# A three-layer graph kernel: selections between the opening tables, another schedule of the counts, a later clear, and two copies on ACT

## The edit

- `JOBS`: steps 0 to 19 carry no job. From step 20 to 223 every step carries one, a `weights` job each third step. Then `counts` jobs sit on 4 of 5 steps, to step 100 of the second layer; on 3 of 5 to its step 220; and on 1 of 3 to the end. Before, the first layer had 2 of 3 throughout (from step 0, the `weights` jobs on the others until step 202) and the second layer 3 of 5. Both place 215 `counts` jobs in the first layer and 176 in the second.
- The second count buffer's ten clears on ACT move from the opening to steps 40, 48, ..., 112.
- DVE makes 24 selections instead of 8 ahead of the loop, spread between the opening's table operations, and the bias operations come behind `hot_keys`. PE waits for the bias at its first products, not ahead of its first step.
- The hot tiles' dense product takes one block every second step instead of every step, 20 steps later. The check of the index ranges (`verdict`) goes from step 20 to step 60.
- Two of the five DVE operations of `split` (the copy of `v_nm` and the high part of y) go to ACT, and `split` is taken one step later.

```diff
-VERDICT = 20
+VERDICT = 60
+START = 20
+FED = 24
@@ JOBS
-for s in range(STEPS):
-    if s < TILES - HOT:
-        if s % 3 == 1:
-            if s // 3 < HOT:
-                JOBS[s] = "weights", s // 3
-            continue
-        free.append(s)
-    elif (s - (TILES - HOT)) % 5 not in (0, 2):
+for s in range(START, STEPS):
+    later = s - (TILES - HOT)
+    if s < START + 3 * HOT and (s - START) % 3 == 1:
+        JOBS[s] = "weights", (s - START) // 3
+    elif s < START + 3 * HOT or (s % 5 if later < 100 else later % 5 not in (0, 2) if later < 220 else later % 3 == 0):
         free.append(s)
@@ dense product, clears
-DENSE_FROM = HOT + 3 * HOT + 4
-LATE_CHUNK = DENSE_FROM + BLOCKS + 4
+DENSE_FROM = HOT + START + 3 * HOT + 4
+LATE_CHUNK = DENSE_FROM + 2 * BLOCKS + 4
-CLEAR_AT = {}
+CLEAR_AT = {START + 20 + 8 * n: (1, n) for n in range(CLEAR_PARTS)}
@@ ACT
-            for n in range(CLEAR_PARTS):
-                clear_counts(1, n)
+            def first_part(c):
+                act.wait_ge(s_yv, c + 1)
+                S.copy(v_nm[:, c, :], YV[:, FEAT:2 * FEAT])
+                S.copy(yall[:, c, 0:FEAT], YV[:, 0:FEAT]).then_inc(s_high, 1)
+                            if layer == 1 and t == CLOSE[j] + 9 + n:
+                                first_part(c)
@@ DVE
-            for step in range(LEAD):
-                select(step)
+            feed(4)                    # then the tables, with feed(1) between them:
...
                                            # iota16, srcmod, ckey, hot_keys, bias3, off_i
...
+            feed(FED - fed[0])
-                dve.wait_ge(s_yv, c + 1)
+                dve.wait_ge(s_high, c + 1)
-                V.tensor_copy(v_nm[:, c, :], YV[:, FEAT:2 * FEAT])
-                link(V.tensor_copy(high, YV[:, 0:FEAT]))
-                        if step + LEAD < STEPS:
+                        if FED <= step + LEAD < STEPS:
                             select(step + LEAD)
-                                if t == CLOSE[j] + 9 + CHUNKS[j].index(c):
+                                if t == CLOSE[j] + 10 + CHUNKS[j].index(c):
                                     split(c)
@@ PE
+                    if at == 0:
+                        pe.wait_ge(s_bias, 1)
-            pe.wait_ge(s_bias, 1)
-                if layer == 0 and DENSE_FROM <= t < DENSE_FROM + BLOCKS:
-                    add_dense(0, t - DENSE_FROM)
+                if layer == 0 and 0 <= t - DENSE_FROM < 2 * BLOCKS and (t - DENSE_FROM) % 2 == 0:
+                    add_dense(0, (t - DENSE_FROM) // 2)
```

More of the change, by code:

```diff
@@ L120 @@
 JOB_OF = {JOBS[s]: i for s, i in JOB_AT.items()}
-DENSE_FROM = HOT + 3 * HOT + 4
-DENSE_LATE = 3
-LATE_CHUNK = DENSE_FROM + BLOCKS + 4
+DENSE_FROM = HOT + START + 3 * HOT + 4
+LATE_CHUNK = DENSE_FROM + 2 * BLOCKS + 4
 ORDER1 = [c for j in range(BANKS) if CLOSE[j] + 2 < LATE_CHUNK for c in CHUNKS[j] if c]
@@ L149, in ring_pieces @@
     return out
-CLEAR_AT = {}
+CLEAR_AT = {START + 20 + 8 * n: (1, n) for n in range(CLEAR_PARTS)}
+assert START + 20 + 8 * CLEAR_PARTS < COUNT_STEPS[FIRST[1]]
 for k in range(2, REGIONS):
@@ L157 @@
     assert COUNT_STEPS[END[k - 2] - 1] + 18 + 2 * CLEAR_PARTS + 2 < COUNT_STEPS[FIRST[k]]
+assert len(CLEAR_AT) == CLEAR_PARTS * (REGIONS - 1)
 def build(nc, x, x_rows, srcs, dsts, types, weights, w1, root1, b1, w2, root2, b2, w3, b3, out):
@@ L289, in build @@
         s_dense, s_hot_sum = sem("s_dense"), sem("s_hot_sum")
+        s_high = sem("s_high")
         s_um, s_cmm, s_cadd, s_cst = sem("s_um"), sem("s_cmm"), sem("s_cadd"), sem("s_cst")
@@ L665, in select, with feed @@
                                 ALU.is_equal, ALU.mult).then_inc(s_sel, 1)
-            for step in range(LEAD):
-                select(step)
+            fed = [0]
+            def feed(n):
+                for _ in range(n):
+                    select(fed[0])
+                    fed[0] += 1
+            feed(4)
+            V.tensor_copy(iota16[:, 0:BANK], iota[:, :])
+            link(V.tensor_scalar_add(iota16[:, BANK:BLOCKS * WIN], iota[:, 0:BLOCKS * WIN - BANK], float(BANK)))
+            feed(1)
+            link(V.tensor_tensor(at_least[:, :], at_least[:, :], capped[:, :], ALU.not_equal))
+            link(V.reduce_max(bad[:, 0:1], at_least[:, :], axis=AX.X))
+            feed(1)
+            link(V.tensor_single_scalar(dst_i[:, :], src_i[:, :], P - 1, ALU.bitwise_and))
+            link(V.tensor_copy(srcmod[:, :], dst_i[:, :]))
+            link(V.tensor_single_scalar(dst_i[:, :], src_i[:, :], P.bit_length() - 1, ALU.logical_shift_right))
+            feed(1)
+            for n, span in enumerate(sorted(set(SPAN))):
+                same = slice(SPAN.index(span) * GROUP, (SPAN.index(span) + SPAN.count(span)) * GROUP)
+                link(V.scalar_tensor_tensor(ckey[:, same], dst_i[:, same], float(span), rel_f[:, same],
+                                            ALU.mult, ALU.add))
+                if n % 5 == 4:
+                    feed(1)
+            link(V.tensor_scalar_add(final_key, ckey[:, TILES - 1:TILES], float(SPAN[-1] * BLOCKS)))
+            link(V.tensor_tensor(final_key, final_key, real[:, :], ALU.mult))
+            link(V.tensor_scalar_add(ckey[:, TILES - 1:TILES], final_key, -float(SPAN[-1] * BLOCKS)))
+            feed(1)
+            link(V.scalar_tensor_tensor(hot_keys, ckey[:, 0:HOT], float(RELS), typ_i[:, 0:HOT], ALU.mult, ALU.add))
+            link(V.tensor_copy(rounded, w12[:, 0:HOT]))
+            link(V.tensor_copy(hot_w[:, 0, :], rounded))
+            feed(1)
+            link(V.tensor_tensor(hot_w[:, 2, :], w12[:, 0:HOT], hot_w[:, 0, :], ALU.subtract))
+            link(V.tensor_copy(rounded, hot_w[:, 2, :]))
+            link(V.tensor_copy(hot_w[:, 1, :], rounded))
+            V.tensor_tensor(hot_w[:, 2, :], hot_w[:, 2, :], hot_w[:, 1, :], ALU.subtract).then_inc(s_hot_keys, 1)
+            feed(1)
             dve.wait_ge(s_ld_w, 96)
@@ L709, in _ @@
                                      None, ALU.min))
+                if k % 2:
+                    feed(1)
             link(V.tensor_scalar(within[:, 0:HOT], base_row[:, 0:HOT], float(RELS), 0.0, ALU.mult, ALU.max))
```

## The program it belongs to

```python
ew = (edge_weight - edge_weight.min()) / (edge_weight.max() - edge_weight.min() + 1e-08)
def conv(x, W, root, b):                       # a relation r for each edge, 4 relations
    m = sum(where(edge_type == r, x[src] @ W[r], 0) for r in range(4)) * ew
    return segment_sum(m, dst) + x @ root + b
h  = conv(relu(conv(x, W1, root1, b1)), W2, root2, b2)
x2 = layernorm(x + h)
e  = concat(x2[src], x2[dst]) @ W + b          # third layer
out = layernorm(x2 + sigmoid(segment_sum(e, dst)) + softplus(x2))
```

## The kernel as it stood

| | us |
|---|---|
| median of three runs | 1025.38 |
| the profiled execution, its own time | 1023.04 |
| its span in the trace | 1021.2 |
| PE busy | 736.7 (72%) |
| DVE busy | 716.3 (70%) |
| POOL busy | 614.2 (60%) |
| ACT busy | 545.2 (53%) |

### Its profile

One profiled execution on the slowest core, in us unless ns is written; L12 is line 12 of the kernel. 1 busy time (PEld: TensorE's weight loads), 2 busy tenths in 40 slices (PEclk: granted clock), 3 DMA queues, 4 the chain that ended last, 5 costly groups with the idle time before them and its releaser, 6 DMA issues.

```text
span 1021.2 us, 16616 instructions
## 1 busy us (share of the span) xinstructions
PE 736.7 (72%) x4120; PEld 517.8 (51%) x4120; DVE 716.3 (70%) x2412; ACT 545.2 (53%) x1398; POOL 614.2 (60%) x650
## 2 busy tenths in 40 slices
PE   4276776677789767697856775576665767889996
PEld 1255544455666545565545554454443545665553
DVE  7777778888877756608676787786767787755545
ACT  9988889888845448514424843257322333233121
POOL 6377777777777777457777777777644565500000
PEclk9967899999999778787766779677785787899999
DMA  6022222222222262111126212342111111109931
GB/s 174 25 54 53 61 57 60 58 63 60 63 64 70 63 224 70 40 41 52 53 55 213 55 53 52 108 159 53 48 33 34 42 42 36 42 2 219 222 79 29
DMA packets 92414, 76.16 MB, mean 75 GB/s; under 512 B 59979, under 2 KB 81214, under 8 KB 92318
## 3 DMA queue, kind: packets, MB, share of 16 engines
q0 software_dynamic: 20672, 42.38, 15.6%
q1 hardware_dynamic: 71358, 32.25, 12.9%
q10 hardware_dynamic: 288, 0.40, 0.1%
HBM read 59.45 MB, written 15.53 MB: 73 GB/s over the span
## 4 chain that ended last, share of the span: by engine, by line
PE 39%; DVE 21%; ACT 21%; issue 12%; POOL 2%; DVEq 2%; DMA 2%; ACTq 0%
PE ps L1229 10%; DVE counts L783 10%; ACT away L436 6%; PE ps L1142 6%; PE ps L1062 5%; ACT hot_src L439 5%; ACT counts L417 4%; ACT scratch L445 4%; DVE sel L664 3%; DVE hot_dst L746 3%; PE ps L1067 3%; PE ps L1140 2%; POOL msg L402 2%; PE ps L1078 2%; PE ps L1111 2%
## 5 line engine op out<-in xcount | busy, mean ns | idle before, releaser
L402 POOL DMA_INDIRECT msg<-h_rows,src_i x323 | 306.7, 950 | 162.7 <-issue 86.8
L402 POOL DMA_INDIRECT msg<-in_x_rows,src_i x323 | 307.3, 951 | 114.4 <-issue 89.6
L783 DVE TENSOR_TENSOR counts<-ps,counts 128x288 f32 (+17 forms) x483 | 230.8, 478 | 179.6 <-PE ps L1078 91.9
L1062 PE MATMUL ps<-sel,msg 128*128 128x96 f32 x1292 | 283.2, 310 | 8.1 <-DMA msg<-in_x_rows,src_i 3.3
L1062 PEld LDWEIGHTS ps<-sel,msg 128*128 128x128 f32 x1292 | 239.4, 231 | 67.6 <-issue 39.5
L436 ACT ACTIVATE away<-iota,srcmod 128x128 f16<-128x128 f16 x459 | 183.0, 399 | 87.7 <-PE ps L1078 59.6
L1067 PE MATMUL ps<-zeros 128*128 128x256 bf16 x646 | 203.0, 314 | 22.2 <-issue 12.9
L664 DVE TENSOR_SCALAR sel<-iota,key,w 128x96 f32<-128x96 f32 x646 | 208.4, 347 | 14.1
L1078 PE MATMUL ps<-hot_dst,hot_src 128*128 128x300 bf16 (+16 forms) x340 | 113.9, 335 | 60.4 <-DVE counts L783 40.5
L439 ACT ACTIVATE hot_src<-away 128x128 bf16<-128x128 f16 x459 | 142.0, 309 | 14.5
L746 DVE TENSOR_SCALAR hot_dst<-iota,ckey 128x600 bf16<-128x600 f16 (+17 forms) x391 | 126.6, 324 | 0.0
(11 more groups left out here) (173 smaller groups left out, 601.7 us busy)
## 6 DMA issues: line engine op xcount, KB each, us to landing
counts_dram<-counts SPq DMA_DIRECT2D x3, 4000.0 KB
counts<-counts_dram SPq DMA_DIRECT2D x15, 800.0 KB, 6.6
msg<-in_x_rows,src_i POOLq DMA_INDIRECT x323, 2.5
msg<-h_rows,src_i POOLq DMA_INDIRECT x323, 2.5
nodes_t<-in_x SPq DMA_DIRECT2D x25, 64.0 KB
h_rows<-h_nm SPq DMA_DIRECT2D x25, 64.0 KB
out_y<-h_nm SPq DMA_DIRECT2D x24, 64.0 KB
wall<-in_w SPq DMA_DIRECT2D x2, 256.0 KB, 3.9
```

Of the source, the lines that this page charges most:

```text
L402: pool.indirect_dma_start(msg[:, step % MSGS, :], None, rows, bass.IndirectOffsetOnAxis(src_i[:, t:t + 1], 0))\
L783: ins = V.tensor_tensor(place, found.rearrange("p (b d) -> p b d", d=span), place, ALU.add)
L1062: T.matmul(ps[:, bass.ds(column, COLS)], msg[:, step % MSGS, :], sel[:, step % SELS, :], start=False, stop=False, skip_group_check=True).t ...
```

## Timing with the edit

Faster: a run takes 1.1% less time than it did.

The changed kernel takes 1013.34 us, the median of four runs (1012.22 to 1014.79), against 1024.35 us for the kernel before beside it (1022.47 to 1027.04): a ratio of 0.9889, 95% interval 0.9853 to 0.9925, faster by 11.0 us. The profiled execution's span is 1012.9 us against 1021.2 us.

A forecast was written before the change was run, and what follows sets the result against it. The prediction took the opening as bound by ACT, whose clears delay the first job. It summed 8 us (first layer), 5 us (second layer, net) and 2 us (copies) to 15 us, so 1010 us, range 995 to 1024.

The forecast's parts named there:

- 7 us from the second with the two copies: Second layer: net 5 us from laying the counts earlier, plus 2 us for two copies DVE loses per chunk.
- I count 8 us for the first layer: First layer: 24 us of early progress, less about 3 us later start and 10 to 15 us clears, counted as 8.
- The prediction's reading of the opening: Opening: ACT's clears (15.34 us) delay the first job to 43.00 us; PE waits, POOL loses 13.01 us, which should go.
- the 20 steps that were to be done by the first job: Opening: PE runs 20 steps without a job before the first job at some 46 us, about 24 us of progress.
- The clears were priced about right: First layer, steps 40 to 112: the moved clears return on an already busy ACT and cost 10 to 15 us.
- The cap by the gathers' own gain of 13 us: First layer: POOL, which issues the gathers, limits the opening's gain to its own 13 us.
- The second layer's terms: Second layer: 28 us saved over the last 70 steps, about 15 us lost over the first 100, about 8 mid-layer; net 5.
- The saving: Second layer's end, where products are wide: fewer jobs over the last 70 steps may save 0.4 us each, 28 us.
- The two copies were put at 2 us: The two copies that DVE loses per chunk: 2 us more gained.
- The strongest way to the other side: Middle of both layers: denser counts make it DVE-bound, costing 30 us against 23 won, about 1032 us; slower overall 0.10.

## Review

### Why the prediction was right, and why its terms were not

The prediction was 1010 us (995 to 1024), and 1013.34 us was measured. It is right in its direction and its size, by a sum in which one term failed and the others were too small. It forecast 8 us from the first layer and 7 us from the second with the two copies; in the two profiled executions the first layer lost 2.6 us (the second began at 459.7 instead of 457.1 us) and the second layer won 11.3 us (433.4 instead of 444.7 us). That these errors nearly cancel is luck.

**The main cause of the gain** is the second layer's schedule of the count jobs. It moves 20 of the 176 jobs from the last hundred steps, where a product fills both banks and PE stood 36.9 us waiting for DVE's additions (3.3 us after the change), to the first hundred. With that part alone undone the kernel took 1023.89 us, so by the times it is worth 10.5 of the 11.0 us. The two copies moved from DVE to ACT are worth 5.8 us (1019.09 us without them), and the clears of the second count buffer, put among the first layer's jobs, cost 4.7 us (1008.69 us with them back in the opening). 10.5 + 5.8 - 4.7 is 11.6 us, close to the measured 11.0: little is left for the rest of the change. Each share is known to a few us only, since executions with the same second layer differ by up to 5.8 us in it. Both halves confirm the sum: schedule and copies alone take 1008.66 us, 16.7 us faster than the kernel before; everything else alone takes 1030.27 us, 4.9 us slower.

**The step that failed** is "I count 8 us for the first layer": the layer's last step came 3.1 us later. The prediction's reading of the opening was right in the main: the gathers' stall of 13.01 us went away, and step 20 started 17.0 us earlier (some 21 us were forecast). But the 20 steps that were to be done by the first job, at 46 us, were ten; the job began at 41.2 us, and PE stood 10.76 us until ACT, held by the bias, read the first bank. The clears were priced about right: 10 to 15 us, and between steps 20 and 120 the lead fell by 15.3 us. With the clears back in the opening these hundred steps took 115.8 instead of 130.0 us.

What was wrong is that the remainder was carried to the layer's end. With the clears back step 224 started at 295.3 us, 14.6 us ahead of the kernel before, and still the last step of the layer came only 1.1 us ahead of it (430.6 against 431.7 us). On the way, from step 224 to 276, that run lost 2.3 us: PE was close behind the gathers (the latest one issued was two to five steps ahead, and a gather takes 2.5 us to land), which come every 1.25 us. From step 276 to 322 it took 72.4 us, the changed kernel 72.2 us and the kernel before 61.2 us. The cap by the gathers' own gain of 13 us was named in the prediction, but not that the layer's end was set by the chain of PE, DVE and ACT: in the changed kernel the last gather of the layer is issued ten microseconds earlier (411.4 against 421.3 us), and the last step is 3.1 us later. In those 46 steps PE's wait for DVE's additions rose from 6.2 to 15.9 us (16.3 us with the clears back), some 10 of the 11 us. Why that wait grew was not shown apart: 4 `counts` jobs in 5 steps instead of 2 in 3, the product of chunk 0 at step 282 and a 4 MB store all lie there; the store lies mostly there in the kernel before too.

**The second layer's terms** were named rightly, and their mechanism held. Forecast were 15 us given back over the first 100 steps, 8 us over the middle, 28 us saved at the end; the traces show 20.5 us (143.4 against 122.9 us), 10.8 us (181.2 against 170.4) and 42.6 us (108.8 against 151.4). The two copies are in these figures too; against the run with the even schedule, which has the copies on ACT as well, they are 23.3, 12.4 and 41.0 us. The saving was mis-sized because it was put at 0.4 us for each of 70 steps: 20 jobs fewer saved 2.1 us each. PE's wait for the addition of a wide product fell from 36.9 to 3.3 us in that stretch, and it is 36.7 us with the even schedule. The two copies were put at 2 us and measured 5.8, out of the 14.3 us of DVE time that they take; which waits make up the 5.8 us was not shown.

**The strongest way to the other side**, denser counts that leave the middle of both layers to DVE and cost 30 us there, came in its cost: 20.5 + 10.8 us in the second layer, and some 11 us at the first layer's end. In the second layer's first hundred steps PE's wait for DVE's additions rose from 15.0 to 32.2 us; DVE itself was busy 75% of them, against 71% before. It did not decide, since the thin end gave 42.6 us and not the 28 that were forecast.

### What to carry to other kernels

A lead won in the opening is worth only what is left of it at the next point where everything meets: follow it stage by stage by the times of one numbered step, since later work on a full engine, or a producer with its own pace, can take all of it. Work moved off a stalled opening is not free; look whether the engine has an idle stretch there now (here 13.37 us on ACT, while the clears take 15.35). And when jobs get wider toward the end of a loop, place few of them there, and more where they are narrow, as long as the other stretches lose less than the wide one wins (here 31.3 us against 42.6).

### What the runs showed of the hardware

While a count buffer is stored, 4 MB in some 14 us, DVE can stand still with no semaphore wait that the profile shows. In the first such store it did so in both kernels; this is the addition in the kernel before and in the changed one:

```profile
380.84 0.47 DVE L783 TENSOR_TENSOR counts<-ps,counts 128x300 f32 x1 [6.58 <-issue]
```

```profile
390.44 0.47 DVE L809 TENSOR_TENSOR counts<-ps,counts 128x300 f32 x1 [5.97 <-issue]
```

The last packets of those stores start at 381.8 and 390.8 us, so both stalls end about when the store does. All five experiments have the stall too, 6.2 to 7.4 us with the first store. What DVE does meanwhile stands in its queue's rows. Ahead of every eighth tile of a region it loads eight offsets from `off_i` in SBUF into registers; this is the load ahead of the stalled addition in the kernel before and in the changed one, and the ten loads of the changed one between the first store and the second (count, shortest, median and longest in ns, first and last start):

```profile
L721 DVEq TENSOR_LOAD <-off_i x1: 5770/5770/5770, 374.9 to 374.9; - x1
```

```profile
L747 DVEq TENSOR_LOAD <-off_i x1: 4878/4878/4878, 385.4 to 385.4; - x1
```

```profile
L747 DVEq TENSOR_LOAD <-off_i x10: 965/1844/1847, 399.3 to 521.8; - x10
```

Beside the store the load takes 5.77 and 4.88 us. In all seven traces no such load takes more than 1.87 us away from the stores, and those that overlap a store by more than 1 us take 3.7 to 6.1 us. So most of the stall is the register load beside the store. The gathers that go out during the store are slower as well: they land in 6.0 us (median from 370 to 395 us in the changed kernel) against 2.5 us over the whole run.
